# Local attention steps of a hybrid model: the norm bound moves into the scaling, and each engine's order of work within a step is changed

**Trace summary.** How to read it: one execution, slowest core, us unless ns; L and a number is a source line. 1 busy time by engine, 2 the same in 40 slices (tenths; PEclk the granted TensorE clock), 3 DMA queues, 4 the chain that set the end, 5 groups by cost and what they waited for, 6 DMA issues and landing times.

```text
span 1891.9 us, 31365 instructions
## 1 busy us (share of the span) xinstructions
PE 1587.9 (84%) x9787; PEld 1268.3 (67%) x9787; DVE 1333.8 (70%) x3495; ACT 1116.8 (59%) x2975; POOL 454.2 (24%) x342
## 2 busy tenths in 40 slices
PE   6999989766555789889878799999986889888986
PEld 5888888334344567776667677777764667766775
DVE  4678877788985777877776555565646877887783
ACT  2355455233221788888777743443425888888885
POOL 1110010000002443434444100000004443434450
PEclk9999999677677999999999999998998999999999
DMA  4000000000010000000000000000000000000000
GB/s 144 1 1 0 0 0 1 1 1 1 1 56 0 2 4 3 1 4 4 2 3 1 4 1 0 0 0 0 0 1 1 4 3 3 2 4 4 3 1 25
DMA packets 15110, 13.49 MB, mean 7 GB/s; under 512 B 11286, under 2 KB 14266, under 8 KB 14650
## 3 DMA queue, kind: packets, MB, share of 16 engines
q1 hardware_dynamic: 15034, 12.55, 2.1%
HBM read 9.41 MB, written 1.05 MB: 6 GB/s over the span
## 4 chain that ended last, share of the span: by engine, by line
PE 59%; DVE 18%; issue 11%; ACT 9%; POOL 2%; DVEq 0%; POOLq 0%; ACTq 0%
PE bank L1740 5%; PE bank L1715 5%; PE bank L1752 4%; PE bank L1681 4%; PE bank L1701 4%; PE bank L1879 3%; PE bank L1727 3%; PE bank L1766 3%; PE bank L1861 2%; DVE arena_ffn L984 2%; PE bank L1883 2%; PE bank L1692 2%; PE bank L1899 2%; PE bank L1956 2%; DVE hvar L1089 2%
## 5 line engine op out<-in xcount | busy, mean ns | idle before, releaser
L556 POOL TENSOR_TENSOR arena_ffn<-arena_ffn 128x1024 f32<-128x1024 f32 x60 | 141.5, 2358 | 397.3 <-DVE arena_ffn L984 397.3
L552 POOL TENSOR_TENSOR inv<-ssq,mhalf 128x16 f32<-128x16 f32 x64 | 188.1, 2940 | 67.9 <-DVE ssq L993 64.4
L1437 ACT ACTIVATE bank<-bank,nmaxF 128x128 f32<-128x128 f32 x512 | 173.3, 340 | 49.7 <-DVE nmaxF L717 48.9
L1367 ACT ACTIVATE prob<-bank,nmax 128x128 f32<-128x128 f32 (+1 forms) x256 | 90.1, 420 | 114.9 <-DVE nmax L717 90.5
L1715 PEld LDWEIGHTS bank<-arena_setup 128*128 128x128 f32 x1024 | 146.1, 206 | 10.2 <-issue 1.3
L1727 PE MATMUL bank<-ident,prob 128*128 128x128 f32 x512 | 83.9, 290 | 79.9 <-DVE prob L1028 55.0
L1727 PEld LDWEIGHTS bank<-ident,prob 128*128 128x128 f32 x512 | 63.1, 148 | 122.8 <-issue 100.9
L1715 PE MATMUL bank<-arena_setup 128*128 128x128 f32 x1024 | 145.2, 288 | 0.0
L540 POOL TENSOR_TENSOR rstd<-var,mhalf 128x2 f32<-128x2 f32 x24 | 17.0, 709 | 524.2 <-DVE var L679 524.2
L1752 PE MATMUL bank<-packF,hT 128*128 128x512 f32 x256 | 130.9, 637 | 11.5 <-DVE arena_ffn L984 9.8
L717 DVE TENSOR_REDUCE nmaxF<-bank 128x4 f32<-128x512 f32 x128 | 88.4, 691 | 70.2 <-PE bank L1715 70.1
(11 more groups left out here) (271 smaller groups left out, 4128.3 us busy)
## 6 DMA issues: line engine op xcount, KB each, us to landing
packF<-in_packF SPq DMA_DIRECT2D x1, 3122.0 KB
arena_history<-in_packG SPq DMA_DIRECT2D x1, 2560.0 KB, 9.8
HS<-XH SPq DMA_DIRECT2D x32, 63.5 KB
X<-in_x_tiled SPq DMA_DIRECT2D x1, 1024.0 KB, 4.9
out_dram<-X SPq DMA_DIRECT2D x8, 128.0 KB, 1.9
arena_setup<-in_const_masks_a SPq DMA_DIRECT2D x1, 512.0 KB, 5.5
HS<-XH SPq DMA_DIRECT2D x32, 0.2 KB
arena_setup<-in_const_rope SPq DMA_DIRECT2D x1, 256.0 KB
```

Of the source, the lines that this page charges most:

```text
L552: pool.tensor_tensor(inv[:, t, :, 0], ssq[:, t, :, 0], mhalf[:, 0:16], ALU.pow).then_inc(sems["inv_ready"], 1)
L556: pool.tensor_tensor(t1[:, t], t1[:, t], t2[:, t], ALU.add).then_inc(sems["rope_sum"], 1)
L1437: ins = act.activation(cols, cols, ACT.Exp, bias=nmaxF[:, u, c:c + 1], accum_out=denF[:, u, c])
```

**Starting point.**

- time, median of 3: 1893.99 us (1893.68 to 1896.01)
- profiled execution: 1894.08 us, span 1891.9 us
- busy share of the span: PE, DVE, ACT, GpSimd: 84%, 70%, 59%, 24%
- chain that ended last: PE, DVE, issue, ACT, GpSimd: 59%, 18%, 11%, 9%, 2%
- 850 to 886 us: PE, DVE, ACT, GpSimd busy; granted clock: 33.19, 27.50, 30.22, 17.18 us of 36; 0.95
- ACT table load (L1388), mean of one: 1283 ns
- rotary sum on GpSimd (L556), mean of one; x60: 2358 ns
- power on GpSimd (L552), mean of one; x64: 2940 ns
- maximum of a score unit on DVE (L717), mean: 691 ns
- rotary products on DVE: L980 and L984, mean: 683 and 414 ns

**Task.**

```python
def l2norm(t):
    return t / jnp.clip(jnp.linalg.norm(t, axis=-1, keepdims=True), 1e-12)
...
for l in range(2):                       # 8 heads of 64, window 64
    qkv = shift_token(x) @ wqkv
    q, k = l2norm(q) * qs, l2norm(k) * ksc
    q, k = rotary_xpos(q, k)             # t*cos*scale + rotate_half(t)*sin*scale
    o = local_attention(q, k, v)         # scores, mask, softmax, values
    x = x + o @ wo
    h = layernorm(shift_token(x)) @ w1 + b1
    a, g = jnp.split(h, 2, axis=-1)
    x = x + (a * gelu(g)) @ w2 + b2
```

**Patch.** On VectorE the lower bound on the sum of squares (a tensor_scalar with max 1e-24) is dropped; the scaling bounds the inverse norm by 1e12 instead, in the same instruction that multiplies. That also drops a semaphore chain. On GpSimd the rotary sums move behind `hidden_rstd` and `final_add`. On VectorE, ScalarE and TensorE the order within a step changes, as the diff shows; the instructions are otherwise the same.

```diff
-                def rope_pool(v, i, t):
-                    pool.wait_ge(sems["rope_ready"], v.at("rope_ready", i, t + 1))
-                    pool.tensor_tensor(t1[:, t], t1[:, t], t2[:, t], ALU.add).then_inc(sems["rope_sum"], 1)
-                    inverse_norms(v, i, t)
-
...
                 def local_step(n, l, i):
-                    _, nxt, m, hid = around(n, l, i)
+                    v, nxt, m, hid = around(n, l, i)
                     fin = m and m[0] is vals[n + 3]
                     if nxt:
                         stage_copy(nxt[1], n + 2 * nxt[2])
-                        rope_pool(nxt[0], nxt[1], 0)
                     if hid:
                         hidden_rstd(hid[0], hid[2])
                     if fin:
                         final_add(m[0], m[1])
                     if nxt:
-                        rope_pool(nxt[0], nxt[1], 1)
+                        rope_sum(nxt[0], nxt[1], 0)
+                        inverse_norms(nxt[0], nxt[1], 0)
+                        rope_sum(nxt[0], nxt[1], 1)
+                        inverse_norms(nxt[0], nxt[1], 1)
...
-            def norms(v, i, t, ch):
+            def norms(v, i, t):
 
 
                 dve.wait_ge(sems["sq_ready"], v.at("sq_ready", i, t + 1))
-                ch.link(dve.tensor_reduce(ssq[:, t], sq[:, t].rearrange("p (h d) -> p h d", d=FHD), AX.X, ALU.add))
-                dve.tensor_scalar(ssq[:, t], ssq[:, t], 1e-24, None, ALU.max).then_inc(sems["ssq_ready"], 1)
+                dve.tensor_reduce(ssq[:, t], sq[:, t].rearrange("p (h d) -> p h d", d=FHD), AX.X, ALU.add).then_inc(sems["ssq_ready"], 1)
 
             def scaled(v, i, t):
 
                 dve.wait_ge(sems["inv_ready"], v.at("inv_ready", i, t + 1))
                 dve.wait_ge(sems["rope_sum"], v.at("rope_sum", i, t + 1))
-                dve.tensor_tensor(qk[:, t].rearrange("p (h d) -> p h d", d=FHD), t1[:, t].rearrange("p (h d) -> p h d", d=FHD),
-                                  inv[:, t].broadcast_to([P, 16, FHD]), ALU.mult).then_inc(sems["qk_ready"], 1)
+                dve.scalar_tensor_tensor(qk[:, t].rearrange("p (h d) -> p h d", d=FHD), inv[:, t].broadcast_to([P, 16, FHD]), 1e12,
+                                         t1[:, t].rearrange("p (h d) -> p h d", d=FHD), ALU.min, ALU.mult).then_inc(sems["qk_ready"], 1)
 
...
+                scaled(v, i, 1)
                 attn_max(v, i, 0, 4, P, nmaxF, F_SCORE_BANKS)
-                scaled(v, i, 1)
+                attn_max(v, i, 1, 4, P, nmaxF, F_SCORE_BANKS)
+                if m:
+                    gated(*m)
+                if hid:
+                    hidden_stats(*hid)
+                weigh(0)
+                weigh(1)
+                if hid:
+                    hidden_apply(*hid)
+                if m:
+                    mlp_end(m[0], m[1])
                 if nxt:
                     rope_part(vn, ni, nl, 0, 0)
-                attn_max(v, i, 1, 4, P, nmaxF, F_SCORE_BANKS)
+                attn_max(v, i, 2, 4, P, nmaxF, F_SCORE_BANKS)
                 if nxt:
                     rope_part(vn, ni, nl, 0, 1)
-                if hid:
-                    hidden_stats(*hid)
-                if nxt:
-                    norms(vn, ni, 0, sch)
-                weigh(0)
-                if m:
-                    gated(*m)
-                weigh(1)
-                attn_max(v, i, 2, 4, P, nmaxF, F_SCORE_BANKS)
-                if nxt:
-                    rope_part(vn, ni, nl, 1, 0)
-                if m:
-                    mlp_end(m[0], m[1])
                 attn_max(v, i, 3, 4, P, nmaxF, F_SCORE_BANKS)
                 weigh(2)
                 if nxt:
-                    rope_part(vn, ni, nl, 1, 1)
+                    norms(vn, ni, 0)
                 weigh(3)
                 if nxt:
-                    norms(vn, ni, 1, sch)
-                if hid:
-                    hidden_apply(*hid)
-                if nxt:
+                    rope_part(vn, ni, nl, 1, 0)
+                    rope_part(vn, ni, nl, 1, 1)
                     scaled(vn, ni, 0)
-                local_residual(v, i, l)
+                    norms(vn, ni, 1)
                 if fin:
                     final_stats(m[0], m[1])
                     norm_apply(m[0], m[1])
-                if nxt:
-                    sch.close()
+                local_residual(v, i, l)
...
+                if m:
+                    prime(ACT.Gelu)
+                    gelus(*m)
+                    prime(ACT.Exp, 1)
                 if nxt:
                     shifted(vn, ni)
-                if m:
-                    prime(ACT.Gelu)
+                local_exp(v, i, 0)
+                local_exp(v, i, 1)
+                take_qkT(v, i, 1)
                 if nxt:
                     squares(vn, ni, 0)
-                if m:
-                    gelus(*m)
-                    prime(ACT.Exp, 1)
-                local_exp(v, i, 0)
-                take_qkT(v, i, 1)
-                local_exp(v, i, 1)
+                middle_values(v, i)
+                probs_copy(v, i, 0)
+                probs_copy(v, i, 1)
+                local_exp(v, i, 2)
+                take_yT(v, i, 0)
+                local_exp(v, i, 3)
                 if nxt:
                     squares(vn, ni, 1)
-                middle_values(v, i)
-                local_exp(v, i, 2)
-                probs_copy(v, i, 0)
-                probs_copy(v, i, 1)
-                local_exp(v, i, 3)
-                take_yT(v, i, 0)
...
-                if nxt:
-                    transpose_x(vn, ni, bank[2])
-                local_scores(v, i, 0)
-                if nxt:
-                    project_qk(vn, ni, nl, 0)
                 if m:
                     hidden_gates(*m, 0)
                     pe.wait_ge(sems["down_used"], v.at("down_used", i, 0))
                     hidden_gates(*m, 1)
+                if nxt:
+                    transpose_x(vn, ni, bank[2])
+                local_scores(v, i, 0)
                 local_scores(v, i, 1)
                 if m:
                     hidden_values(*m)
                 transpose_qk(v, i, 1)
                 if nxt:
-                    project_qk(vn, ni, nl, 1)
-                transpose_probs(v, i, 0)
-                local_scores(v, i, 2)
+                    project_qk(vn, ni, nl, 0)
                 if m:
                     hidden_out(*m)
+                local_scores(v, i, 2)
+                transpose_probs(v, i, 0)
+                transpose_probs(v, i, 1)
                 local_scores(v, i, 3)
-                transpose_probs(v, i, 1)
                 pe.wait_ge(sems["down_used"], v.at("down_used", i, 0))
                 weigh_values(v, i, 0)
+                if nxt:
+                    project_qk(vn, ni, nl, 1)
+                transpose_probs(v, i, 2)
                 if m:
                     pe.wait_ge(sems["m_down_used"], m[0].at("m_down_used", m[1], 1))
                 weigh_values(v, i, 1)
-                transpose_probs(v, i, 2)
-                if nxt:
-                    project_values(vn, ni, nl, 0)
                 transpose_probs(v, i, 3)
                 weigh_values(v, i, 2)
                 weigh_values(v, i, 3)
@@ -1825,6 +1816,7 @@
                     pe.wait_ge(sems["yT_ready"], v.at("yT_ready", i, 3))
                     transpose_hidden(hid[0], hid[2])
                 if nxt:
+                    project_values(vn, ni, nl, 0)
                     project_values(vn, ni, nl, 1)
                     transpose_qk(vn, ni, 0)
```

More of the change, by code:

```diff
@@ L122 @@
     "win": {
-        "dve_chain": F_UNITS, "ssq_chain": NT, "stage_ready": 1, "xT_psum": 1, "xT_ready": 1, "qk_psum": NT, "sq_ready": NT,
+        "dve_chain": F_UNITS, "stage_ready": 1, "xT_psum": 1, "xT_ready": 1, "qk_psum": NT, "sq_ready": NT,
         "v_psum": NT, "v_ready": NT,
@@ L569, in final_rstd, with rope_sum @@
                     pool.tensor_tensor(rstd[:], var[:], mhalf[:, 0:NT], ALU.pow).then_inc(sems["rstd_ready"], 1)
+                def rope_sum(v, i, t):
+                    pool.wait_ge(sems["rope_ready"], v.at("rope_ready", i, t + 1))
+                    pool.tensor_tensor(t1[:, t], t1[:, t], t2[:, t], ALU.add).then_inc(sems["rope_sum"], 1)
                 def local_step(n, l, i):
-                    _, nxt, m, hid = around(n, l, i)
+                    v, nxt, m, hid = around(n, l, i)
                     fin = m and m[0] is vals[n + 3]
@@ L998, in scaled @@
                 dve.wait_ge(sems["rope_sum"], v.at("rope_sum", i, t + 1))
-                dve.tensor_tensor(qk[:, t].rearrange("p (h d) -> p h d", d=FHD), t1[:, t].rearrange("p (h d) -> p h d", d=FHD),
-                                  inv[:, t].broadcast_to([P, 16, FHD]), ALU.mult).then_inc(sems["qk_ready"], 1)
+                dve.scalar_tensor_tensor(qk[:, t].rearrange("p (h d) -> p h d", d=FHD), inv[:, t].broadcast_to([P, 16, FHD]), 1e12,
+                                         t1[:, t].rearrange("p (h d) -> p h d", d=FHD), ALU.min, ALU.mult).then_inc(sems["qk_ready"], 1)
```

(3 more changed lines are left out.)

**Effect.** Change in run time: -4.0%.

The kernel with the change takes 1820.53 us (median of four executions, 1815.31 to 1827.06) against 1894.8 us (median of four, 1893.68 to 1896.01) for the kernel before on the same chip: ratio 0.9604, with a 95% interval of 0.9578 to 0.963. That is 74 us or 4% faster, and better than the range of the forecast (1826 to 1882 us).

The account below looks back on a forecast made before the run. It took TensorE, busy 33.19 of 36 us, as the local loop's nearest bound. 24 x 1.3 + 8 x 1.5 = 43 us, less some 3 us at loop edges, gave 40 us saved: 1854 us, range 1826 to 1882 us.

Parts of the forecast that it names:

- the variance and the pause behind it are where the time sits: Layer-0 local step: variance takes 1.57 us until the rotary sum ends, TensorE stands 2.65 us; about 4 us could be had.
- second term: Behind TensorE's pause before the first transposes: slow transposes and the scores behind them lose an estimated 1.3 us to the clock.
- the bound's removal just drops two small instructions: On VectorE: the change also drops two small instructions; no separate size was given.
- The step length read from the trace: Local loop before the change: a layer-0 step lasts 28.3 us, a layer-1 step of the first block some 29.6 us.
- Replaying one step by the durations of the rows, I get some 27 us: Local step after the change: some 27 us, about 1.3 us less than 28.3, counted for 24 steps.
- its second half paced by VectorE and ScalarE in turn: Second half of a changed step: rotary products, squares, copies, then both value projections in a row; no separate size.
- 1.5 us less in the eight layer-1 steps: Layer-1 local steps: each of eight becomes 1.5 us shorter, entering the sum as 8 x 1.5.
- although their final norm now stands ahead of the residual: Layer-1 steps: the final norm ahead of the residual was a reservation on the 1.5 us gain, without its own size.
- two new TensorE pauses could make it slower: Each step: late third maximum and late second projection open slow-clock gaps, costing 1 us more than saved: 1926 us; slower 0.08.
- The late second projection: Second query/key projection on TensorE: now waits for rotary products that come behind the third maximum; no separate size.

**Why the prediction was right in direction and wrong in size.**

The prediction was 1854 us (1826 to 1882), 40 us less than before; the kernel took 1820.5, 74 us less.

**The main cause of the measured outcome** is one small instruction. The hidden variance, a tensor_scalar of 128x2, stood on VectorE behind the start of GpSimd's rotary sum, waited for its end (some 1.57 instead of 0.17 us in 28 of the 32 steps), and everything up to the first probabilities waited with it, TensorE too. With nothing changed but this instruction's form, a tensor_reduce that doesn't wait, the kernel took 1841.0 us, ratio 0.9718 [0.9696, 0.9741]: 53 of the 74 us. By the traces it shortened the two loops by 50.0 us, the whole change by 64.8. With the variance's power ahead of the rotary sum and the bound inside the scaling as in the change, but GpSimd's final add left in its old place and no new order on the other engines, the loops were 51.7 us shorter.

The Trainium skill, page "SBUF — State Buffer", section "Who interferes with whom", states an exclusive lock on the SBUF ports that VectorE and GpSimd share: tensor_scalar can take it, as can an instruction with two SBUF inputs against a GpSimd instruction that reads SBUF, and tensor_reduce never does on trn2. The traces agree in all three: the variance at 1.57 against 0.16 us as a reduction, the scaling (two inputs in SBUF) at 3.36 us instead of 1.22 when it started just after a sum, and a reduction of 1.21 us beside a sum at its usual length.

**That the variance and the pause behind it are where the time sits**: right. The prediction put the pause at 2.65 us and named the 1.57 us. Its second term there, 1.3 us lost to the lower clock behind the pause, has the right size (1.4 us measured) but comes in one step of three only, so some 3.1 us of a step could be had and not 4.

**That the bound's removal just drops two small instructions**: this was missed. With GpSimd's new order but the bound kept, the kernel became slower, 1915.2 us (ratio 1.0099 [1.0073, 1.0124]): the rotary sum then held the bound up for 1.96 us in the layer-0 steps, which ate all that the freed variance gave, and layer 1 became longer. With the bound inside the scaling and the same GpSimd order the two loops were 33 us shorter than before.

**The step length read from the trace (28.3 us, "some 29.6 us" in layer 1)**: mis-sized. The first was one of the long steps, of which there is one in three; the mean is 27.3 us. The second ran across the change of layer; the steps with a final norm took 31.4 us.

**"Replaying one step by the durations of the rows, I get some 27 us"**: the forecast gave an ordinary step 27 us, 1.3 us less than before, with its second half paced by VectorE and ScalarE in turn. This is the step that failed most. Measured: 25.0 us, 2.3 less than the mean before, with TensorE busy for 24.0 and idle for only 1.0. The hand-overs of the second half hardly hold TensorE: in the step from 838.06 to 863.04 us its longest wait there is 0.30 us. Where the replay got its 2 us too much isn't shown, but the rows offer a likely source. The durations of TensorE's groups in one such step add up to 27.7 us when laid end to end, since a listed group overlaps the next one:

```profile
862.84 1.88 PE L1759 MATMUL bank<-packF,hT 128*128 128x512 f32 x4
...
864.55 1.04 PE L1752 MATMUL bank<-ident,arena_attn 128*128 128x128 f32 x8
```

The value projections end at 864.72 by their row, behind the start of the transposes that follow. The error of 2 us is nearly as large as the whole gain of a step, 2.3 us. A bound would have been at hand: TensorE was busy for 24.0 us of a 26.8 us step before, and a replay far above that needs a pause for every microsecond, each to be named.

**"1.5 us less in the eight layer-1 steps"**: wrong twice. Four steps carry the final norm from marker to marker in full, and each won 3.8 us, 15 us in all against the 12 forecast. Part of it is the clock again: in the three of these steps looked at before it was granted at 0.90 to 0.94 on average, in the two stretches looked at in the kernel after at 1.00. **"although their final norm now stands ahead of the residual"** named a real cost: with the residual put back ahead of it, these steps took 25.7 us instead of 27.6, so that part of the change loses 7.7 us in these steps and 6.2 us over both loops. The kernel so mended took 1814.0 us (1812.7 to 1820.0), against 1820.5 (1815.3 to 1827.1) for the change; the steps in the trace, not the totals, settle it.

**That two new TensorE pauses could make it slower**: it didn't come about. The late second projection waits 0.20 to 0.33 us for the rotary products in an ordinary step of the first block (in steps with a final norm 0.97 to 0.99), and the clock stays at 1.00 in ordinary steps.

**What the new order of the three engines adds**: by the loops about 13 us over the kernel that has the variance's power ahead of the rotary sum, the bound inside the scaling and the final add in its old place (754.0 against 740.9 us). The place of the final add is in this difference too; it was not run apart. It makes 0.3 us a step, 1.2 us in each of the four with a final norm, and the rest at the ends. A part of VectorE's new order alone, probabilities and gated products ahead of the hidden statistics, gave 1.1 us a step (1867.5 us, ratio 0.9855 [0.9808, 0.9901]). It also carried the variance past the rotary sum, so how much of this is the order itself isn't shown. The ways overlap; their gains don't add up.

How much of the gain is the clock was not run by itself. An estimate from the rows: one step in three was 1.4 us longer at the lower level, so about 0.45 us of the 2.3 us of an ordinary step.

**What to carry to other kernels.**

When a tiny VectorE instruction has a long duration in the trace, look at what GpSimd runs at that moment and whether the two end together; then change the instruction's form or its place before reordering the engines. Look also at which instruction the GpSimd work will meet next, since a moved wait can come out dearer. Measure a loop over several steps, by one instruction that occurs once in each, and hold a replay against the busiest engine's own time.

**What the runs showed of the hardware.**

- The wait depends on who starts first, and goes both ways. In the kernel after, the scaling starts 0.16 us ahead of the second rotary sum; it keeps its 1.21 us, and the sum takes 3.27 instead of 2.36:

```profile
862.39 1.21 DVE L999 SCALAR_TENSOR_TENSOR arena_attn<-inv,arena_ffn 128x1024 f32<-128x1024 f32 x1
...
862.55 3.27 POOL L568 TENSOR_TENSOR arena_ffn<-arena_ffn 128x1024 f32<-128x1024 f32 x1 [0.86 <-DVE arena_ffn L985]
```

- GpSimd's power of 128x16 (2.91 us, both inputs in SBUF) did not hold up a tensor_scalar: in the kernel before, the normalisations of the hidden state (hn, 128x64) ran beside one at 0.30 us each, three of every four wholly inside it, and with nothing on GpSimd they took 0.31 us in the kernel after. The same instruction does wait for an add: with a rotary sum still running it took 0.64 to 0.65 us in the kernel with both the bound in the scaling and GpSimd's new order. The section of the Trainium skill named above has the lock held for the whole GpSimd instruction; for the power the measurement says otherwise.
- The same pause of 2.65 us left the clock at 1.00 in one step and brought it to 0.50 in another. Longer pauses did not lower it more often: with GpSimd's new order and the bound kept, the pause was 3.03 to 3.07 us in 16 layer-0 steps, the clock stayed at 1.00 in twelve of them, and those took 27.2 to 27.3 us, the other four 28.7 to 30.1. With pauses of 1.33 us and less (the variance as a reduction, or the final add left in its old place) no such fall was seen in the ordinary steps looked at.
- The linear attention between the loops, the same code in every kernel, took 401.9 us in the kernel with the residual put back, 405.3 us in the one with the variance as a reduction, 409.5 us in the kernel after and 418.5 us in the one with the final add between the rotary sums. Its last 118 us in the one with the reduction and then in the one with the final add between the sums, where the mean granted clock was 0.90 and 0.77:

```profile
1337.00:1455.57 118.57, 91.61 (x551) 69.21 (x550) 72.26 (x194) 53.99 (x146) 30.70 (x17) 0.90 0.01 1
```

```profile
1350.00:1468.28 118.28, 91.59 (x485) 72.42 (x485) 65.83 (x171) 44.48 (x130) 30.77 (x17) 0.77 0.01 1
```

  Whether the clock is the whole of the difference isn't shown. These two, whose loops differ by 2 us, were 13 us apart in total, so a difference of that size says nothing of the part that was changed.
